# Local attention of a fused attention and MoE block: float32 probabilities and values, one 18-column product per block

## The chip, the cores and the metric

One core of a Trainium2 chip runs the whole block in one launch. The metric is the device time of one execution in microseconds (us), lower is better. The kernel before was timed three times: 429.98, 430.43 and 433.43 us, median 430.43.

## The reference, cut to what matters

Four sequences of 512 tokens with 128 features (16 heads of 8) go through a layer norm, then an attention block and a mixture of experts, whose results are added. Of the attention, linear attention and local attention are mixed by a gate. The change touches the local attention alone, and there the last two steps:

```python
qh, kh, vh = (t.reshape(B, S, 16, 8).transpose(0, 2, 1, 3) for t in (q, k, v))
# for each offset off = -32 .. 32: s = (qh . kh shifted by off) * scale + rel_bias[off + 64]; -inf outside
attn = softmax(scores, axis=0)          # over the 65 offsets
out  = sum over off of attn[off] * (vh shifted by off)
```

## The kernel before, in words

Every engine runs a program of its own, written out by hand; nothing orders it but the text and semaphores (`wait_ge`, `then_inc`). A wait stops its whole engine.

A batch (one sequence, b = 0 to 3) is cut into eight blocks of 64 queries, and each block sees 128 keys. Heads go in pairs, eight pairs a batch, so the local attention is a loop of 32 steps, n = 8 b + p. A step has two halves g of four blocks, 512 columns of PSUM each.

What a step does on each engine:

- TensorE (PE), for each g: `scores_for_exp` writes the transposed scores of the pair into one of three PSUM banks (lines L599 for the bias, L604 for keys and queries), and in the first three batches `scores_for_max` writes the scores of the pair that is two half batches ahead (L575, L578), of which only the row maxima are used. Then `values` of the step before (L621, L622), and then one of seven steps of the linear attention (`linear`: L643, L646, L650, L655, L658), transposes of the outputs (L629) or of the maxima (`negmax_rows`, L587), and parts of the projections for batches 2 and 3 (L522, L526, L532), the router's logits (L559) in batch 0 and gate products (L666 to L668) in batch 3.
- ScalarE (ACT): the exponential of each half twice from PSUM (L1124), once as float32 into `pe`, once as float16 into `p1`; buffers for two steps.
- GpSimd (POOL): `p2 = pe - p1`, the rest as a second float16 (L466). `values` multiplies `p1` and `p2` with `vaug`.
- VectorE (DVE): `take_max` (L1364), and `take_values` (L1431), which sums three partial products and takes them from PSUM.

`vaug` holds the values as three bfloat16 parts side by side, each with a column for the sum of the probabilities (1 in the first part, 0 in the others): 54 columns for a pair. The parts are made by ACT (`v_first`, `v_second`: L1003 to L1020) and POOL (`value_rest` L436, `value_third` L440) before the loop for batches 0 and 1, inside it for 2 and 3. The ones and zeros are set by two DVE memsets at the very start (L1303, L1304), ahead of the layer norm's statistics (L1223).

Queries and keys of a batch are split into three bfloat16 parts as well (high, middle, low) and spread by DMAs. For batches 2 and 3 ACT makes the high parts, POOL subtracts (L392, L396), DVE makes the middle parts at p = 4 (`mid_queries`, `mid_keys`), POOL the low ones; then SyncE (SP) issues twelve DMAs for queries and keys (L272, L257), and after them, in its queue, the negated maxima (`negmax_in`, L283) without which the next batch's first `scores_for_exp` doesn't start.

Behind the loop (from 206.5 us) come the gate, the projections and the experts.

Of the kernel before, what the change touches and what calls it, by code (L numbers as in the profile page):

```python
# [5 lines left out]
def attention_and_moe_block(nc, x, vecs, rows, w_loc, w_more, rel_t, b1_cols, b2, w1, w2,  # L6
# [3 lines left out]
    f32, f32r, bf16, f16 = mybir.dt.float32, mybir.dt.float32r, mybir.dt.bfloat16, mybir.dt.float16  # L10
# [3 lines left out]
    P = 128  # L14
# [27 lines left out]
    VW = SPLITS * 2 * VG  # L42
# [16 lines left out]
    with ctx:  # L59
# [43 lines left out]
        vres_01 = sw("vres_01", [P, 2, NBLK * P], f32)  # L103
# [35 lines left out]
        vres = [vres_01[:, 0, :], vres_01[:, 1, :], rt_room[:, :], lin_t[:, 2 * S:4 * S]]  # L139
# [4 lines left out]
        def sg(name, shape, dt):  # L144
# [42 lines left out]
            v_ps v1_done v32_done vres_done v2_done v3_done vaug_set  # L187
# [3 lines left out]
            st_ps p_done p1_done p2_done pv_ps pv_taken o_normed oT_ps oT_done  # L191
# [24 lines left out]
        vpart = lambda b, k: vaug[:, b, :, :, k * 2 * VG:(k + 1) * 2 * VG].rearrange("p i n (h c) -> p (i n) h c", h=2)[:, :, :, 0:HD]  # L216
# [131 lines left out]
        def _(pool):  # L348
# [84 lines left out]
            def value_rest(b):  # L433
                pool.wait_ge(s["v1_done"], b + 1)
                pool.wait_ge(s["v32_done"], b + 1)
                nc.gpsimd.tensor_tensor(heads(vres[b]), heads(vres[b]), vpart(b, 0), ALU.subtract).then_inc(s["vres_done"], 1)  # L436

            def value_third(b):
                pool.wait_ge(s["v2_done"], b + 1)
                nc.gpsimd.tensor_tensor(vpart(b, 2), heads(vres[b]), vpart(b, 1), ALU.subtract).then_inc(s["v3_done"], 1)  # L440

# [9 lines left out]
            value_rest(0)  # L451
            value_third(0)
            value_rest(1)
            value_third(1)
# [4 lines left out]
            for n in range(NPAIR * NB):  # L459
                for g in range(2):  # L460
                    c = slice(g * 512, (g + 1) * 512)
                    pool.wait_ge(s["p_done"], 2 * n + g + 1)
                    pool.wait_ge(s["p1_done"], 2 * n + g + 1)
                    if n >= 2 and g == 0:
                        pool.wait_ge(s["pv_ps"], n - 1)
# [18 lines left out]
                if b == 1:  # L484
                    if p == 1:
                        value_rest(2)
# [1203 lines left out]
```

## Time and profile before

| what | value |
| --- | --- |
| median of 3 runs | 430.43 us |
| profiled execution | 431.57 us, span 429.8 us |
| granted TensorE clock, mean | 0.941 |
| busy share of the span | PE 86%, PE loads 69%, DVE 73%, ACT 72%, POOL 34% |
| loop of 32 steps | 56.47 to 206.50 us |

Times in rows are microseconds from the span's start, unless ns stands there. PEld is the load of a stationary operand into the array; a float32 product is recorded as two loads and two matmuls. Matmul records overlap, so where PE is in its queue is read from the start of one load to the start of the next.

### The profile page before, as it was taken

The page shows a single profiled execution, that of the slowest core. Times are in us where ns is not written, and L with a number is a line of the kernel's source. Part 1 is how long each engine was busy: PE and PEld are TensorE (multiplying, and loading weights), DVE is VectorE, ACT ScalarE, POOL GpSimd, SP SyncE. Part 2 cuts the span into 40 slices and gives each one's busy share as a digit, 9 for nine tenths or more (in the row PEclk, how much of TensorE's full clock was granted, in tenths as well). Part 3 has the DMA queues.
Part 4 walks back from the last instruction along what each step waited for, and adds up shares of the span by engine and source line. Part 5 has one row for each costly group of instructions (what it writes and reads, how often), then busy time and mean ns, then how long its engine had stood idle before and what let it go on. Part 6 is the DMA issues. An engine that isn't in the chain of part 4 may idle for free. (4 is left out here: it accounts for less than half of the span.)

```text
span 429.8 us, 7196 instructions
## 1 busy us (share of the span) xinstructions
PE 371.5 (86%) x2610; PEld 295.0 (69%) x2610; DVE 313.0 (73%) x594; ACT 308.7 (72%) x470; POOL 145.7 (34%) x153
## 2 busy tenths in 40 slices
PE   1456589888884999897999999999999999999992
PEld 0243358786763788576468888888888888888882
DVE  3896947845884598858497868677786877878677
ACT  3287378956964599669858867778777878888860
POOL 6027656984899678645300101010100000000000
PEclk9995869989988699899889999999999999999998
DMA  8879100052005200120300112121121313131103
GB/s 175 157 178 226 41 5 4 0 157 71 6 2 153 75 6 7 33 73 1 103 2 2 50 42 81 49 76 48 45 79 51 98 49 98 44 100 47 31 3 98
DMA packets 24739, 27.56 MB, mean 64 GB/s; under 512 B 2352, under 2 KB 16169, under 8 KB 24696
## 3 DMA queue, kind: packets, MB, share of 16 engines
q1 hardware_dynamic: 24702, 27.10, 24.0%
q8 instruction: 21, 0.34, 0.4%
q14 instruction: 14, 0.11, 0.1%
q10 hardware_dynamic: 2, 0.00, 0.0%
HBM read 15.70 MB, written 1.11 MB: 39 GB/s over the span
## 5 line engine op out<-in xcount | busy, mean ns | idle before, releaser
L1616 DVE TENSOR_TENSOR hidl<-hid,hidh 128x1024 fp32r<-128x1024 f32 x64 | 77.9, 1224 | 46.3 <-ACT hidh L1181 24.9
L1178 ACT ACTIVATE hid<-ps,b1c 128x512 f32<-128x512 f32 x128 | 81.4, 682 | 31.3 <-PE ps L824 31.3
L466 POOL TENSOR_TENSOR p<-pe,p 128x512 f16<-128x512 f32 x64 | 77.3, 1218 | 34.3 <-ACT pe L1124 24.9
L1181 ACT ACTIVATE hidh<-hid 128x1024 fp32r<-128x1024 f32 x64 | 67.9, 1062 | 2.0
L1364 DVE TENSOR_REDUCE nm<-ps 128x4 f32<-128x512 f32 x64 | 43.1, 688 | 28.5 <-PE ps L578 28.2
L822 PE MATMUL ps<-hFh,w1h 128*128 128x512 f32 x128 | 52.0, 407 | 0.0
L1124 ACT ACTIVATE pe<-ps,small 128x512 f32<-128x512 f32 x64 | 44.2, 691 | 10.6 <-PE ps L604 10.3
L824 PE MATMUL ps<-hFh,w1l 128*128 128x512 f32 x128 | 50.2, 392 | 0.0
L823 PE MATMUL ps<-hFl,w1h 128*128 128x512 f32 x128 | 49.9, 390 | 0.0
L838 PE MATMUL ps<-hidh,w2h 128*128 128x512 f32 x128 | 49.9, 390 | 0.0
L840 PE MATMUL ps<-hidh,w2l 128*128 128x512 f32 x128 | 49.8, 389 | 0.0
L839 PE MATMUL ps<-hidl,w2h 128*128 128x512 f32 x128 | 49.8, 389 | 0.0
L1124 ACT ACTIVATE p<-ps,small 128x512 f16<-128x512 f32 x64 | 44.5, 695 | 0.0
L1431 DVE TENSOR_REDUCE ot<-ps 64x72 f32<-64x216 f32 x64 | 24.1, 377 | 19.9 <-PE ps L622 19.4
L599 PE MATMUL ps<-idr,bt_r 128*128 128x256 f32 x128 | 36.5, 369 | 2.4 <-DMA q_even<-mvz 2.3
L575 PE MATMUL ps<-bs,identh 128*128 128x512 bf16 x64 | 27.8, 434 | 11.3 <-DMA k<-ks 8.1
L503 POOL TENSOR_TENSOR xs<-xs,abn 128x512 f32<-128x512 f32 x4 | 5.3, 1334 | 89.1 <-ACT abn L1190 89.1
L621 PE MATMUL ps<-vaug,p 128*128 128x54 bf16 x256 | 19.5, 188 | 13.6 <-POOL p L466 13.1
L599 PEld LDWEIGHTS ps<-idr,bt_r 128*128 128x128 f32 x128 | 22.0, 209 | 8.8 <-issue 5.1
L824 PEld LDWEIGHTS ps<-hFh,w1l 128*128 128x128 f32 x128 | 24.0, 188 | 5.4
L840 PEld LDWEIGHTS ps<-hidh,w2l 128*128 128x128 f32 x128 | 24.0, 188 | 5.0
L839 PEld LDWEIGHTS ps<-hidl,w2h 128*128 128x128 f32 x128 | 24.0, 188 | 5.0
(266 smaller groups left out, 768.4 us busy)
## 6 DMA issues: line engine op xcount, KB each, us to landing
wb<-routing_scratch SPq DMA_DIRECT2D x32, 256.0 KB, 3.2
k<-ks SPq DMA_DIRECT2D x18, 128.0 KB, 2.5
w1r<-in_w SPq DMA_DIRECT2D x8, 256.0 KB, 4.1
w2r<-in_w SPq DMA_DIRECT2D x8, 256.0 KB, 4.4
q_even<-qz SPq DMA_DIRECT2D x6, 256.0 KB, 4.2
q_odd<-qz SPq DMA_DIRECT2D x6, 256.0 KB, 5.5
q_even<-qz SPq DMA_DIRECT2D x12, 128.0 KB, 2.4
q_odd<-qz SPq DMA_DIRECT2D x12, 128.0 KB, 2.4
```

Source lines behind the costliest of these rows:

```text
L466: nc.gpsimd.tensor_tensor(p2[:, n % 2, c], pe[:, n % 2, c], p1[:, n % 2, c], ALU.subtract).then_inc(s["p2_done"], 1)
L599: mm(bank[:, half * 256:(half + 1) * 256], bt_r[:, h, :], idr[:, :, :].rearrange("p a c -> p (a c)"), start=(half == 0), stop=False)
L822: mm(o, w1h[:, e % 2, w], hFh[:, c], start=True, stop=False)
L823: mm(o, w1h[:, e % 2, w], hFl[:, c], start=False, stop=False)
L824: mm(o, w1l[:, e % 2, w], hFh[:, c], start=False, stop=True).then_inc(s["h_ps"], 1)
L838: mm(o, w2h[:, e % 2, ch, :], hidh[:, u % 2, ch, :], start=(ch == 0), stop=False)
L839: mm(o, w2h[:, e % 2, ch, :], hidl[:, u % 2, ch, :], start=False, stop=False)
L840: last = mm(o, w2l[:, e % 2, ch, :], hidh[:, u % 2, ch, :], start=False, stop=(ch == NC - 1))
L1124: A(buf[:, n % 2, g * 512:(g + 1) * 512].rearrange("p (i a c) -> p i a c", a=2, c=BQ), src, ACT.Exp, bias=small[:, 1:2]).then_inc(s[done], 1)
L1178: A(hid[:, u % 2, ch, :], ps[:, ch, :], ACT.Gelu, bias=b1c[:, e * NC + ch:e * NC + ch + 1]).then_inc(s["hid_done"], 1)
L1181: A(hidh[:, u % 2, c, :], hid[:, u % 2, c, :], ACT.Copy).then_inc(s["hidh_done"], 1)
L1616: V.tensor_tensor(hidl[:, u % 2, c, :], hid[:, u % 2, c, :], hidh[:, u % 2, c, :].bitcast(f32), ALU.subtract).then_inc(s["hidl_done"], 1)
```

## The change

- `vaug` becomes float32 with 18 columns a pair (8 values and a one for each head); the halves and thirds and what made them (`value_rest`, `value_third`, `v_second`, the second copy in `v_first`, one of the two memsets) go.
- ACT makes one exponential a half, float32, into `pe`, now with buffers for three steps; POOL's subtraction goes.
- `values` makes one float32 product a block with `pe` as the stationary operand, 8 a step instead of 16.
- `take_values` becomes a copy.
- The middle parts of the queries and keys of batches 2 and 3 move from DVE to ACT (`mid_parts`, p = 4), POOL's waits for its own subtraction become others, and DVE's first split of expert weights moves from p = 6 to p = 7.

The diff, cut:

```diff
-    VW = SPLITS * 2 * VG
+    VW = 2 * VG
+    PE_RING = 3
...
-        p1 = sb("p1", [P, 2, 1024], f16, prob_ctx)
-        p2 = sb("p2", [P, 2, 1024], f16, prob_ctx)
-        pe = sb("pe", [P, 2, 1024], f32, prob_ctx)
+        pe = sb("pe", [P, PE_RING, 1024], f32, prob_ctx)
-        vaug = sw("vaug", [P, NB, NBLK, NPAIR, VW], bf16)
+        vaug = sw("vaug", [P, NB, NBLK, NPAIR, VW], f32)
...
             for n in range(NPAIR * NB):
-                for g in range(2):
-                    c = slice(g * 512, (g + 1) * 512)
-                    pool.wait_ge(s["p_done"], 2 * n + g + 1)
-                    pool.wait_ge(s["p1_done"], 2 * n + g + 1)
-                    if n >= 2 and g == 0:
-                        pool.wait_ge(s["pv_ps"], n - 1)
-                    nc.gpsimd.tensor_tensor(p2[:, n % 2, c], pe[:, n % 2, c], p1[:, n % 2, c], ALU.subtract).then_inc(s["p2_done"], 1)
...
                 for i in range(NBLK):
                     if i % 4 == 0:
-                        te.wait_ge(s["p2_done"], 2 * n + i // 4 + 1)
+                        te.wait_ge(s["p_done"], 2 * n + i // 4 + 1)
                     o = ps[:, 6, i * VW:(i + 1) * VW]
-                    c = slice(i * P, (i + 1) * P)
-                    mm(o, p1[:, n % 2, c], vaug[:, b, i, p, :], start=True, stop=False)
-                    last = mm(o, p2[:, n % 2, c], vaug[:, b, i, p, :], start=False, stop=True)
+                    last = mm(o, pe[:, n % PE_RING, i * P:(i + 1) * P], vaug[:, b, i, p, :], start=True, stop=True)
...
-                A(vpart(b, 0), heads(v_bank(b)), ACT.Copy).then_inc(s["v1_done"], 1)
-                A(vres[b], v_bank(b), ACT.Copy).then_inc(s["v32_done"], 1)
+                A(v_of(b), heads(v_bank(b)), ACT.Copy).then_inc(s["v_done"], 1)
...
-                    for buf, done in ((pe, "p_done"), (p1, "p1_done")):
-                        A(buf[:, n % 2, g * 512:(g + 1) * 512].rearrange("p (i a c) -> p i a c", a=2, c=BQ),
-                          src, ACT.Exp, bias=small[:, 1:2]).then_inc(s[done], 1)
+                    A(pe[:, n % PE_RING, g * 512:(g + 1) * 512].rearrange("p (i a c) -> p i a c", a=2, c=BQ),
+                      src, ACT.Exp, bias=small[:, 1:2]).then_inc(s["p_done"], 1)
...
+                if b + 2 < NB and p == 4:
+                    mid_parts(b + 2)
...
-            V.memset(va[:, :, 0:2, HD], 1.0).then_inc(s["vaug_set"], 1)
-            V.memset(va[:, :, 2:2 * SPLITS, HD], 0.0).then_inc(s["vaug_set"], 1)
+            V.memset(va[:, :, :, HD], 1.0).then_inc(s["vaug_set"], 1)
...
-                    last = V.tensor_reduce(ot[o:o + 64, :, p, :], src[:, :, half, :, :], AX.X, ALU.add)
+                    last = V.tensor_copy(ot[o:o + 64, :, p, :], src[:, :, half, :])
```

PE's queue at the first `values`, in step n = 1 of batch 0 (names: `idr`, `bt_r` the bias; `k`, `q_even` keys and queries of the batch; `bs`, `q_odd` those for the maxima). Before:

```order
L599 MATMUL ps<-idr,bt_r 128x256 [waits p1_done]
L599 MATMUL ps<-idr,bt_r 128x256
L604 MATMUL ps<-q_even,k 128x2x64 x4
L575 MATMUL ps<-bs,identh 128x512 [waits max_taken]
L578 MATMUL ps<-k,q_odd 128x128 x4
L621 MATMUL ps<-vaug,p 128x54 [waits p2_done,v3_done]
L622 MATMUL ps<-vaug,p 128x54
```

Now:

```order
L570 MATMUL ps<-idr,bt_r 128x256 [waits p_done]
L570 MATMUL ps<-idr,bt_r 128x256
L575 MATMUL ps<-q_even,k 128x2x64 x4
L546 MATMUL ps<-bs,identh 128x512 [waits max_taken]
L549 MATMUL ps<-k,q_odd 128x128 x4
L591 MATMUL ps<-vaug,pe 128x18 [waits p_done,v_done]
L591 MATMUL ps<-vaug,pe 128x18 x3
```

The place in the queue is the same; the 54-column products, whose wait is for POOL (`p2_done`), have become half as many of 18 columns, whose wait is for ACT (`p_done`), and no operand has two bytes.

ACT's queue in step p = 4 of batch 0 (`kvs` is the linear attention's state, `qz` and `ks` the parts of queries and keys, `rt_room` and `lin_t` hold the float32 values before they are split). Before:

```order
L1124 ACTIVATE pe<-ps,small 128x512 [waits p2_done,st_ps]
L1124 ACTIVATE p<-ps,small 128x512
L1073 ACTIVATE kvs<-ps 128x129 [waits lin_ps]
L1010 ACTIVATE vaug<-ps 128x32x2x8 [waits v_ps]
L1011 ACTIVATE lin_t<-ps 128x512
L1124 ACTIVATE pe<-ps,small 128x512 [waits pv_ps,p2_done,st_ps]
```

Now:

```order
L1080 ACTIVATE pe<-ps,small 128x512 [waits st_ps]
L1034 ACTIVATE kvs<-ps 128x129 [waits lin_ps]
L978 ACTIVATE vaug<-ps 128x64x8 [waits v_ps]
L967 ACTIVATE qz<-qk_0 64x8x64 [waits left_made]
L967 ACTIVATE qz<-qk_0 64x8x64
L968 ACTIVATE ks<-qk_0 128x512
L1080 ACTIVATE pe<-ps,small 128x512 [waits pv_ps,st_ps]
```

The second exponential and the float32 copy are gone, the wait for POOL too, and the three middle parts stand behind `kvs`, which waits for PE's L650 of the same step.

DVE's queue at the very start (`mvz` and `vaug` are tiles that are set once, `st` the statistics of the tokens `xs`). Before:

```order
L1301 MEMSET mvz 12x2048
L1303 MEMSET vaug 128x256x2
L1304 MEMSET vaug 128x256x4
L1306 TENSOR_SCALAR small<-vec 128x1 [waits vecs_in]
L1223 BN_STATS st<-xs 128x6 [waits x_in0]
```

Now:

```order
L1255 MEMSET mvz 12x2048
L1257 MEMSET vaug 128x512
L1259 TENSOR_SCALAR small<-vec 128x1 [waits vecs_in]
L1177 BN_STATS st<-xs 128x6 [waits x_in0]
L1177 BN_STATS st<-xs 128x6 x3
```

Two memsets of 512 and 1024 two-byte elements a partition have become one of 512 four-byte elements, ahead of the statistics.

## Rows read from the trace of the kernel before

**Rows 1.** The page's costliest groups: busy us, mean ns; idle before, releaser.
```profile
L466 POOL TENSOR_TENSOR p<-pe,p 128x512 f16<-128x512 f32 x64 | 77.3, 1218 | 34.3 <-ACT pe L1124 24.9
...
L1124 ACT ACTIVATE pe<-ps,small 128x512 f32<-128x512 f32 x64 | 44.2, 691 | 10.6 <-PE ps L604 10.3
...
L621 PE MATMUL ps<-vaug,p 128*128 128x54 bf16 x256 | 19.5, 188 | 13.6 <-POOL p L466 13.1
```

**Rows 2.** Busy time by stretch, batches 0 and 2 of the loop, and all four.
```profile
core 0: us, PE busy (x) PEld busy (x) DVE busy (x) ACT busy (x) POOL busy (x), PEclk, DMA share, GB/s
56.47:97.24 40.77, 37.83 (x403) 31.97 (x403) 24.55 (x49) 31.37 (x56) 30.95 (x31) 0.90 0.16 46
...
140.32:170.20 29.88, 29.19 (x362) 24.42 (x363) 23.63 (x48) 24.26 (x44) 21.55 (x25) 0.89 0.09 27
...
sum 150.03, PE 130.09 PEld 104.17 DVE 102.57 ACT 114.66 POOL 111.03; mean PE 32.52 PEld 26.04 DVE 25.64 ACT 28.66 POOL 27.76
```

**Rows 3.** Timeline of PE's loads in one step: start, us.
```profile
70.95 0.30 PEld L599 LDWEIGHTS ps<-idr,bt_r 128*128 128x128 f32 x2
...
71.48 0.10 PEld L575 LDWEIGHTS ps<-bs,identh 128*128 128x128 bf16 x1
...
71.93 0.10 PEld L621 LDWEIGHTS ps<-vaug,p 128*128 128x128 f16 x1
...
72.36 0.97 PEld L646 LDWEIGHTS ps<-wm,hA 128*128 128x128 f32 x8
```

**Rows 4.** The same view in batch 3, 512-column products.
```profile
184.84 0.19 PEld L667 LDWEIGHTS ps<-lin_t,wm 128*128 128x128 f32 x1 [0.24 <-issue]
...
185.69 0.19 PEld L668 LDWEIGHTS ps<-win_t,wm 128*128 128x128 f32 x1 [0.24 <-issue]
```

**Rows 5.** The same view at the end of batch 0.
```profile
93.28 0.42 PEld L658 LDWEIGHTS ps<-ident,lt 128*128 128x128 f32 x4
93.67 3.65 PEld L559 LDWEIGHTS ps<-wm,hF 128*128 128x128 f32 x32
```

**Rows 6.** Timeline of PE's loads and of DVE, first step of batch 1.
```profile
99.62 0.30 PEld L643 LDWEIGHTS ps<-hA,wm 128*128 128x128 f32 x2
102.68 0.30 PEld L522 LDWEIGHTS ps<-hA,wloc 128*128 128x128 f32 x2 [2.77 <-issue]
...
100.04 0.76 DVE L1431 TENSOR_REDUCE ot<-ps 64x72 f32<-64x216 f32 x2
```

**Rows 7.** Timeline of SP's queue and of PE's loads, end of batch 1.
```profile
128.80 3.80 SPq L272 DMA_DIRECT2D q_odd<-qz  x6
...
140.32 0.50 PEld L599 LDWEIGHTS ps<-idr,bt_r 128*128 128x128 f32 x2 [2.66 <-DMA q_even<-mvz]
```

**Rows 8.** Timeline of DVE at the start.
```profile
5.94 0.48 DVE L1303 MEMSET vaug<- 128x512 bf16 x1 [1.95 <-issue]
9.94 0.91 DVE L1304 MEMSET vaug<- 128x1024 bf16 x1 [3.52 <-issue]
...
10.51 1.62 DVE L1223 BATCH_NORM_STATS2 st<-xs 128x6 f32<-128x128 f32 x8
```

**Rows 9.** DMA issues from 1.7 us, the second batch's tokens: KB, us to landing.
```profile
xs<-in_x SPq DMA_DIRECT2D x1, 256.0 KB, 3.4
```

**Rows 10.** Busy time by stretch before the loop; DMA share is the last but one.
```profile
20.00:24.00 4.00, 4.00 (x13) 1.99 (x12) 3.93 (x19) 2.95 (x6) 0.00 (x0) 1.00 0.00 1
24.00:35.00 11.00, 3.22 (x29) 3.03 (x28) 9.62 (x23) 8.84 (x14) 3.83 (x4) 0.81 1.03 236
```

**Rows 11.** Timeline of PE, the first product of the local attention.
```profile
35.31 0.58 PE L575 MATMUL ps<-bs,identh 128*128 128x512 bf16 x1 [8.10 <-DMA k<-ks]
```

**Rows 12.** Timeline of DVE before the loop: two pairs of operations of one size.
```profile
18.74 2.28 DVE L1314 TENSOR_TENSOR win_t<-lin_t,qlT 128x2048 f32<-128x2048 f32 x1
...
42.99 0.18 DVE L1372 CAST nms<-nm 128x32 bf16<-128x32 f32 x1
...
46.01 2.88 DVE L1492 TENSOR_TENSOR bt_r<-win_t,bt_r 64x2048 fp32r<-64x2048 f32 x1
...
53.49 1.22 DVE L1372 CAST nms<-nm 128x32 bf16<-128x32 f32 x1
```

More of the change, by code:

```diff
@@ L7, in attention_and_moe_block @@
                             routing_scratch, out):
-    f32, f32r, bf16, f16 = mybir.dt.float32, mybir.dt.float32r, mybir.dt.bfloat16, mybir.dt.float16
+    f32, f32r, bf16 = mybir.dt.float32, mybir.dt.float32r, mybir.dt.bfloat16
     ALU, ACT, AX = mybir.AluOpType, mybir.ActivationFunctionType, mybir.AxisListType
@@ L472, in _ @@
                 if b + 2 < NB:
-                    if p in (2, 4):
-                        pool.wait_ge(s["p2_done"], 2 * n + 2)
+                    if p == 2:
+                        pool.wait_ge(s["residual_cols"], 1)
+                        pool.wait_ge(s["negmax_split"], h + 2)
                     if p == 2:
@@ L1008, in v_first_half @@
                 i = slice(k * NBLK // 2, (k + 1) * NBLK // 2)
-                dst = vaug[:, b, i, :, 0:2 * VG].rearrange("p i n (h c) -> p (i n) h c", h=2)[:, :, :, 0:HD]
-                A(dst, heads(ps[:, 7, :]), ACT.Copy).then_inc(s["v1_done"], 1)
-                A(vres[b][:, k * S:(k + 1) * S], ps[:, 7, :], ACT.Copy).then_inc(s["v32_done"], 1)
+                dst = vaug[:, b, i, :, :].rearrange("p i n (h c) -> p (i n) h c", h=2)[:, :, :, 0:HD]
+                A(dst, heads(ps[:, 7, :]), ACT.Copy).then_inc(s["v_done"], 1)
             def residual(b):
@@ L1016, in residual @@
                     A(xs[:, t, :], xs[:, t, :], ACT.Identity, bias=st[:, t, 15:16], scale=st[:, t, 13:14]).then_inc(s["residual_made"], 1)
-            def v_second(b):
-                act.wait_ge(s["vres_done"], b + 1)
-                A(vpart(b, 1), heads(vres[b]), ACT.Copy).then_inc(s["v2_done"], 1)
             act.wait_ge(s["ident_made"], 2)
@@ L1110, in _ @@
                     if n == 0 and g == 0:
-                        act.wait_ge(s["v3_done"], 1)
                         act.wait_ge(q_in[1][0], 16 * NTERM)
-                    if n == 1 and g == 0:
                         act.wait_ge(s["z_ready"], NT)
                         act.wait_ge(s["zT_done"], NT)
-                    if n >= 2:
-                        act.wait_ge(s["p2_done"], 2 * n - 3 + g)
-                        if g == 0:
-                            act.wait_ge(s["pv_ps"], n - 1)
+                    if n >= PE_RING and g == 0:
+                        act.wait_ge(s["pv_ps"], n - PE_RING + 1)
                     if g == 1 and n % NPAIR == 3:
@@ L1132, in _ @@
                     v_first_half(*V_SLOTS[p])
-                if b == 1 and p == 2:
-                    v_second(2)
-                if b == 1 and p == 6:
-                    v_second(3)
+                if b + 2 < NB and p == 4:
+                    mid_parts(b + 2)
                 if p == 5:
```

58 lines of the change are left out of this document (16 added, 42 removed).

## Prediction, made before the changed kernel ran

> **What bounds the kernel now.** The page's costliest groups come first: who waits for whom. In the loop the values products of PE waited 13.6 us, nearly all of it for POOL's subtraction (L466); POOL in turn waited for the exponential `pe` of ACT, 64 times 0.69 us, and subtracts for 1.2 us twice a step [rows 1]. So the step's chain is two exponentials on ACT, a subtraction on POOL, values on PE. The table of windows by batch then says how full each engine is: in the 150.0 us of the four batches PE's loads are busy 104, DVE 103, ACT 115, POOL 111 [rows 2]. None is full; the granted clock is 0.90 and 0.89 in the two batches shown.
>
> How much room PE has decides this change, and overlapping records don't tell it. In the timeline of PE's loads one block's start to the next block's start is its price where nothing waits [rows 3]: bias, keys and queries of a half (L599, L604) 70.95 to 71.48 = 0.53; maxima of a half (L575, L578) 71.48 to 71.93 = 0.45; the sixteen 54-column values products 71.93 to 72.36 = 0.43, that is 0.027 each. Eight float32 loads take 0.97 from the start of the first to the end of the last, one alone 0.19 (the one row [rows 4] has of that), so (0.97 - 0.19)/7 = 0.111 a load, and a float32 product with two loads 0.223. With 8 moving columns instead of 128 it is the same: (3.65 - 0.19)/31 = 0.112 [rows 5]. A group of four transposes takes 93.28 to 93.67 = 0.39 [rows 5], a float32 product of 512 columns 184.84 to 185.69 = 0.85 [rows 4].
>
> The loop's stream on PE, counted from the code: 48 halves with maxima x 0.98 and 16 without x 0.53 = 55.5; 96 small float32 products (64 of the linear attention, 16 of window values, 16 of logits) x 0.223 = 21.4; 17 of 512 columns x 0.85 = 14.5; 17 groups of transposes x 0.39 = 6.6; 31 values steps x 0.43 = 13.3 (the last one stands behind the loop). Together 111.3. The loop is 150.0, so 38.7 are waits and low clock.
>
> **Values: the term that costs.** Eight float32 products instead of sixteen two-byte ones: 8 x 0.223 = 1.78 a step for 0.43, so +1.35, in 31 steps +41.8. The stream grows to 153.1, more than the whole loop takes now. The price is that of [rows 5], whose shape (128 x 128 float32 stationary, 8 moving columns) is next to this one; the bounds are 0.20 (less for a shorter overlap) and 0.25 a product, -5 to +6 in the sum, and I don't expect to see the ends.
>
> **What is freed.** ACT loses 2 x 0.69 a step and POOL 2 x 1.2 [rows 1]. Neither is the bound any longer once PE streams without a break, so this gives back only the waits in the 38.7: a half's exponential has a whole half of PE's queue (0.98 or more) plus the step's extras as its cover, and the value products wait for it alone. DVE's 103 and ACT's 115 - 31 x 1.39 = 72 lie well below 153. `take_values` as a copy is off the path.
>
> **Waits that stay.** I keep three.
> - Low clock in the first batch: 0.90 of 40.77 is a loss of 4.1 [rows 2]; PE comes as late out of the wait before it as now, but has less idle time later; half, 2.1 (bounds 0 and 4.1).
> - First step of batch 1: from L643 to the gate's first product 3.06 pass, of which L643 is 0.54 by its neighbours; PE waits there for DVE, whose two `take_values` take 0.76 [rows 6]. The copy of a third of the elements saves about 0.5 of that, by the elements: 2.0 stay (bounds 0 and 2.5).
> - The DMA chain into batch 2: from SP's issue for the queries of batch 2 to the first product of that batch 11.5 pass (128.80 to 140.32), and PE stood 2.66 [rows 7]. After the change PE streams p = 0 to 4 up to the state of the linear attention (L650): 5 x (1.96 + 1.78) = 18.7, and 8.0 of extras by the prices above. Then `kvs` and its semaphores 0.5, the middle parts now on ACT, two of them before the queries can go (1.4, at the 0.69 of an operation of this size), and POOL's two low ones at 1.2, 2.4: 31.0. With 11.5 the batch's first product can't start before 42.5. The stream of the batch is 8 x 3.74 + 9.7 = 39.6 (9.7 of the 42.5 of extras that the four batches share), so PE waits 2.9 (bounds 0, if ACT's and POOL's part overlaps, and 6). Queued behind the three middle parts on ACT is the second exponential of p = 4, which comes some 2.1 later; PE's values wait for it, with a step of 3.74 as cover, so nothing is added. Behind the twelve DMAs in SP's queue stand the negated maxima, as before; they are in the 11.5.
> - For batch 1's own parts, made ahead of the loop, and batch 3's, I add nothing. POOL's new waits (for the split maxima instead of its own subtraction) stand in a queue that has 77 us less to do [rows 1], and the split of expert weights that DVE does a step later is wanted behind the loop only.
>
> Loop: 153.1 + 2.1 + 2.0 + 2.9 = 160.1, +10.1.
>
> **The start.** DVE's two memsets end at 6.42 and 10.85; the second shows 0.91 busy behind 3.52 of "issue", so as time it is 4.43 for 1024 elements, the first 3.99 to 6.42 = 2.43 for 512; the statistics start at 10.51, within the records' overlap, right behind [rows 8]. Now one memset of 512 four-byte elements stands there: it takes between its record 0.48 and 2.43, so the statistics can start at 6.4 or somewhat sooner. The tokens don't hold them: the second batch's were issued at 1.77 and land 3.4 later, at 5.2 [rows 9]. So everything behind DVE moves by about 4.1. Between that and the loop lie DMAs: between 20 and 24 their share is 0.00, then 1.03 [rows 10], so they are idle for four microseconds and then full, and the spread of keys and queries, which the first product waited 8.10 for at 35.31 [rows 11], can move up by those 4 (bounds 0 and 4.3). Further, POOL's work on values is gone: an operation of 2048 columns took 2.28 alone and 2.88 with POOL's beside it, a cast 0.18 and 1.22 [rows 12]; I take back 0.6 and 1.0. Start: -5.6, bounds -1 and -6.5.
>
> **Behind the loop** only the last step's values are longer, 1.35, and no longer wait for POOL, about 1: +0.3 (bounds -1 and +1.4). The experts don't change.
>
> **Sum.** The profiled execution is 431.57 for a span of 429.8. +10.1 - 5.6 + 0.3 = +4.8 gives 436.4; its time stands 1.14 above the median of the runs, so about 435.2 beside 430.43. I say 435.0.
>
> **Rivals.**
> - The clock. In the batch after the DMA wait the granted clock is 0.89 of 29.88, a loss of 3.3: 6.6 us of it ran at the lower of the two levels (1.2 GHz), though PE's loads are busy for 24 us, and what stood ahead of it was the 2.66 of waiting [rows 2, 7]. If the wait stays at 2.9, the fall can stay, and now PE is the bound, so the 3.3 are lost in full: 438.5. Against it: the wait is no longer preceded by small ones. Chance 0.12.
> - The start stays. If the float32 memset takes as long as both two-byte ones (the same bytes as 1024 elements of them, 4.43) the statistics start 2 us later than I put them, and if the DMAs into the loop don't move with DVE at all, -5.6 becomes -1.6: 439.2. For it: the second memset's time goes by elements or by bytes, the rows can't say. Chance 0.09.
> - Cheap small products, the other side: not slower. If a float32 product of 18 columns streamed at the two-byte ones' 0.027 a load, eight of them would be 8 x 2 x 0.027 = 0.43, as now, the stream would stay at 111, and what is freed on ACT and POOL would come through: POOL's 13.6 of waiting goes [rows 1] and more behind it, until the DMA chain is the limit (31.0 - 5 x 1.35 + 11.5 = 35.8 against a batch's stream of 39.6 - 8 x 1.35 = 28.8, a wait of 7.0, and perhaps 3 of the same into batch 1): 111.3 + 2.1 + 2.0 + 7.0 + 3 = 125.4 for the loop, 435.2 - (160.1 - 125.4) = 400.5. It decides at a load of some 0.10: below that the term of +41.8 sinks under the freed waits. Against it stand both rows with 0.111 and 0.112 [rows 3, 5]. Chance 0.06. The Trainium skill has a rule that would bring this about: the page "TensorE: Matmul & The Clock Gate", section "Back-to-back issue gap", puts products of 1 to 64 columns at about 60 cycles, an issue floor of 25 ns. By that rule the time would be this rival's; for two-byte products the trace agrees (0.027), for float32 with 8 columns it doesn't (0.112).
> - Waits shorter than I keep them (the DMA chain hidden, no cold start): 7.0 less in the loop, 428. Chance 0.07, of which 0.04 falls below the bound of faster.
>
> **How the numbers follow.** The forecast, 435.0, has 0.66; its own range is 429.5 to 439.5 by the bounds of waits and start. One per cent, 4.3 us, is about what a measurement of this kernel tells from no change: the borders are 426.1 and 434.7. Faster: 0.06 + 0.04 = 0.10. Same: 0.32 of the forecast's 0.66, 0.03 of shorter waits, 0.02 and 0.01 of the two slow rivals = 0.38. Slower: 0.34 + 0.10 + 0.08 = 0.52. The range from 428 to 441 takes in the forecast and the two slow rivals and leaves out the cheap products and the outer ends, some 0.18.
>
> **What would show it.** The value products: 512 float32 loads at 0.11 each from start to start, and blocks of 1.8 a step. PE's waits in the loop below 10, where they and the low clock were 38.7; a loop of about 160, with a gap of some 3 at the first product of batch 2. DVE's statistics at about 6.4, the first product of the local attention at about 31, the loop at about 51 instead of 56.5. I am wrong if a load is below 0.10; if the chain to batch 2 is much longer because ACT's middle parts come late; or if waits of the step survive next to a PE that has no room left, in which case the loop reaches 170.

## The result and the profile after

The changed kernel takes 453.6 us (median of 4 runs, 452.3 to 457.0) beside 430.2 (429.3 to 433.4) for the kernel before: a ratio of 1.054, 95% interval 1.046 to 1.062. It is slower, as forecast, but by 23 us instead of 5, and outside the range of 428 to 441. The profiled execution took 454.43 us for a span of 452.6. Where one execution of a version took over 1.5% longer than its fastest, the median and the ratio below are those of the others.

The page's costliest groups answer to [rows 1]: POOL's subtraction is gone, ACT has 64 exponentials instead of 128, and the values stand in the list with 512 float32 loads.

```profile
L591 PE MATMUL ps<-vaug,pe 128*128 128x18 f32 x512 | 66.0, 273 | 0.0
L591 PEld LDWEIGHTS ps<-vaug,pe 128*128 128x128 f32 x512 | 64.8, 205 | 0.5 <-issue 0.5
L1080 ACT ACTIVATE pe<-ps,small 128x512 f32<-128x512 f32 x64 | 42.6, 684 | 35.7 <-PE ps L575 35.6
```

The value products wait for nobody (0.0 where [rows 1] had 13.6), and ACT waits 35.6 us for PE. The bound has gone to PE. The busy times by batch, as in [rows 2], say the same and one thing more:

```profile
core 0: us, PE busy (x) PEld busy (x) DVE busy (x) ACT busy (x) POOL busy (x), PEclk, DMA share, GB/s
49.76:95.84 46.08, 46.08 (x404) 41.09 (x403) 20.45 (x46) 21.50 (x37) 10.45 (x15) 0.92 0.19 54
95.84:143.34 47.50, 44.80 (x368) 37.74 (x368) 22.26 (x51) 21.55 (x37) 10.44 (x15) 0.86 0.14 40
143.34:189.36 46.02, 46.02 (x362) 40.56 (x363) 21.41 (x49) 16.47 (x28) 3.13 (x9) 0.78 0.06 18
189.36:227.57 38.21, 38.21 (x310) 32.08 (x309) 18.13 (x67) 19.48 (x37) 1.28 (x1) 1.00 0.10 30
```

PE is busy for all of the batches but 2.7 us, the other engines for less than half, and the granted clock is 0.86 and 0.78 in the two batches in the middle. The loop lasts from 49.76 to 227.57, 177.8 us. The timeline of PE's loads in a step answers to [rows 3]:

```profile
56.62 0.43 PEld L549 LDWEIGHTS ps<-k,q_odd 97*128 97x128 bf16 x4
57.01 1.86 PEld L591 LDWEIGHTS ps<-vaug,pe 128*128 128x128 f32 x16
58.80 0.30 PEld L497 LDWEIGHTS ps<-hA,wloc 128*128 128x128 f32 x2
```

A step's values take 57.01 to 58.80 = 1.79 us where 1.78 was forecast, so the surplus is somewhere else. The same view in the next batch:

```profile
99.51 3.54 PEld L591 LDWEIGHTS ps<-vaug,pe 128*128 128x128 f32 x16
102.93 0.55 PEld L612 LDWEIGHTS ps<-hA,wm 128*128 128x128 f32 x2
105.39 0.28 PEld L493 LDWEIGHTS ps<-hA,wloc 128*128 128x128 f32 x1 [1.91 <-issue]
...
140.25 0.51 PEld L627 LDWEIGHTS ps<-ident,lt 128*128 128x128 f32 x4
143.34 0.29 PEld L570 LDWEIGHTS ps<-idr,bt_r 128*128 128x128 f32 x1 [2.58 <-DMA q_even<-mvz]
```

The same block takes 3.42 there (99.51 to 102.93), nearly twice as long, with nothing waited for inside. The two waits that the prediction kept are there in their size: 1.91 behind L612, and 2.58 for the DMAs into batch 2. Windows laid around these places show the granted clock (PEclk, the last number but two, as a share of 2.4 GHz):

```profile
83.09:90.33 7.24, 7.24 (x73) 6.91 (x71) 3.64 (x10) 2.36 (x4) 1.14 (x5) 1.00 0.66 185
90.33:95.84 5.51, 5.51 (x35) 5.51 (x34) 0.29 (x2) 0.60 (x1) 0.00 (x0) 0.63 0.54 158
95.84:108.87 13.03, 12.67 (x53) 8.98 (x54) 3.39 (x7) 3.83 (x6) 0.00 (x0) 0.50 0.01 4
...
143.34:163.01 19.67, 19.67 (x100) 16.25 (x101) 5.68 (x12) 6.29 (x11) 0.00 (x0) 0.50 0.12 35
163.01:179.87 16.86, 16.86 (x168) 15.71 (x166) 9.42 (x18) 7.18 (x14) 0.93 (x4) 0.99 0.01 4
```

The clock falls to 1.2 GHz inside the router's logits (90.33 to 95.84, 16 products of 8 columns), where PE has been busy without a break for more than 7 us, and it stays there to 108.9; it is low again from 143.0, where the DMA wait ends, to 163.5, with PE busy for all of 19.67 us. In the trace's clock record the low stretches in the loop last 3.4, 17.1 and 20.5 us.

The start answers to [rows 8, 11]. DVE's one memset, the statistics, the second operation behind them, and PE's first product of the local attention (this one from PE's timeline):

```profile
4.43 0.48 DVE L1257 MEMSET vaug<- 128x512 f32 x1 [0.43 <-issue]
...
4.78 1.62 DVE L1177 BATCH_NORM_STATS2 st<-xs 128x6 f32<-128x128 f32 x8
...
7.11 1.36 DVE L1182 TENSOR_SCALAR st<-st 128x8 f32<-128x8 f32 x1
...
31.04 0.58 PE L546 MATMUL ps<-bs,identh 128*128 128x512 bf16 x1 [8.06 <-DMA k<-ks]
```

The statistics begin 5.7 us earlier, the first product 4.3, the loop 6.7. A part of the 5.7 is lost at once: the operation at 7.11 took 0.17 in the kernel before (at 12.85); now it stands for 1.36, beside a memset of POOL's from 7.06 to 8.44.

### The profile page after: what moved, and what is told of

The parts are those of the page before. It is cut to its first block and busy times, and to the rows that moved or that the text cites. A ratio compares the mean times of both kernels' runs of the same rounds, so it can differ in the third digit from the quotient of the medians.

```text
span 452.6 us, 6950 instructions
## 1 busy us (share of the span) xinstructions
PE 417.8 (92%) x2610; PEld 343.5 (76%) x2610; DVE 291.4 (64%) x587; ACT 269.8 (60%) x402; POOL 51.8 (11%) x81
## 5 line engine op out<-in xcount | busy, mean ns | idle before, releaser
L591 PE MATMUL ps<-vaug,pe 128*128 128x18 f32 x512 | 66.0, 273 | 0.0
L591 PEld LDWEIGHTS ps<-vaug,pe 128*128 128x128 f32 x512 | 64.8, 205 | 0.5 <-issue 0.5
L1080 ACT ACTIVATE pe<-ps,small 128x512 f32<-128x512 f32 x64 | 42.6, 684 | 35.7 <-PE ps L575 35.6
L1384 DVE COPY ot<-ps 64x72 f32<-64x72 f32 x64 | 14.8, 231 | 50.0 <-PE ps L591 49.5
L807 PEld LDWEIGHTS ps<-hidh,w2h 128*128 128x128 f32 x128 | 24.0, 188 | 5.0
L792 PEld LDWEIGHTS ps<-hFl,w1h 128*128 128x128 f32 x128 | 24.1, 189 | 4.5
```

The costliest lines, as they stand in the source:

```text
L591: last = mm(o, pe[:, n % PE_RING, i * P:(i + 1) * P], vaug[:, b, i, p, :], start=True, stop=True)
L792: mm(o, w1h[:, e % 2, w], hFl[:, c], start=False, stop=False)
L807: mm(o, w2h[:, e % 2, ch, :], hidh[:, u % 2, ch, :], start=(ch == 0), stop=False)
```

## Experiments

Theory C says that PE's clock falls and stays low when the stream is float32 loads with few moving columns, even if PE never stands; its rival W says that waits alone do it. Both were tried in the changed kernel. Beside them, the price of the loads and the start were taken apart. Times are medians; the kernel before stood at 429.8 to 430.2 beside all of them. The low stretches given for a run are those of its one profiled execution.

**More columns in the value products.**

```diff
-                    o = ps[:, 6, i * VW:(i + 1) * VW]
-                    last = mm(o, pe[...], vaug[:, b, i, p, :], start=True, stop=True)
+                    o = ps[:, 6, i * 64:(i + 1) * 64]
+                    c0 = min(VW * p, NPAIR * VW - 64)
+                    last = mm(o, pe[...], vaug[:, b, i, :, :].rearrange("p n c -> p (n c)")[:, c0:c0 + 64], start=True, stop=True)
...
```

> The changed kernel, with 64 moving columns in each value product instead of 18 (the pair's 18 and its neighbours', written side by side into the bank; only the 18 are taken), so the same 512 float32 loads and nothing else moved. Theory C (the granted clock falls and stays low where PE's stream is float32 loads with few moving columns, though PE never stands): the blocks of values stay at 1.78 us at the full clock, the low stretches of 17.1 and 20.5 us in the loop shrink to what the kernel before had there (3.4 and 10.2), the loop goes from 177.8 to about 165, the time from 453.6 to about 441. Theory W (the waits of some 2 to 3 us at the first steps of batches 1 and 2 make the clock fall, and how long it stays low has nothing to do with the columns): the low stretches stay, 451 to 455.

Measured: 445.7 us, ratio 1.036 (1.029 to 1.042). The low stretches are 10.2 and 10.2 us, the loop 170.3. The windows over them:

```profile
96.00:106.20 10.20, 9.76 (x39) 6.72 (x37) 3.38 (x7) 2.80 (x5) 0.00 (x0) 0.50 0.11 30
106.20:140.40 34.20, 32.67 (x323) 29.18 (x320) 18.87 (x44) 18.50 (x33) 10.44 (x15) 1.00 0.18 50
140.40:150.60 10.20, 9.39 (x42) 7.53 (x42) 3.09 (x6) 1.55 (x3) 0.00 (x0) 0.50 0.27 79
```

More columns in the same loads made the kernel 7.9 us faster. W can't say that; C holds for how long the clock stays low. C had expected 3.4 and 10.2 us and a time of 441; that the clock falls at the two places all the same C alone doesn't explain.

**One rounding to float16.**

```diff
-        vaug = sw("vaug", [P, NB, NBLK, NPAIR, VW], f32)
+        vaug = sw("vaug", [P, NB, NBLK, NPAIR, VW], f16)
...
-        pe = sb("pe", [P, PE_RING, 1024], f32, prob_ctx)
+        pe = sb("pe", [P, PE_RING, 1024], f16, prob_ctx)
...
```

> The changed kernel with probabilities and values as single float16 (one exponential, one two-byte product of 18 columns a block; less precise than the reference asks of the split). Isolates the price of the float32 loads: values 0.22 us a step instead of 1.78, stream 155 - 50 = 105 us. Loads are the whole price: loop 120 to 130, the waits of the DMA chain into batches 1 and 2 now show (5 to 8 each), the time 400 to 410 (DVE's memset of two-byte columns gives 2 of the start back). If one exponential, the copy and the moved middle parts cost something of their own, the time stays above 420.

Measured: 403.4 us, ratio 0.939 (0.934 to 0.944), loop 128.3. Probabilities and values are rounded once here; the lines left out add unused tiles that keep the places in memory. The values block goes from 58.81 to 59.05:

```profile
58.81 0.31 PEld L593 LDWEIGHTS ps<-vaug,pe 128*128 128x128 f16 x8
59.05 0.30 PEld L499 LDWEIGHTS ps<-hA,wloc 128*128 128x128 f32 x2
...
125.71 0.50 PEld L572 LDWEIGHTS ps<-idr,bt_r 128*128 128x128 f32 x2 [7.23 <-DMA q_even<-mvz]
```

That is 0.24 us a step for 1.79, so a two-byte product costs 0.030 where a float32 one costs 0.223. Taken together, the rest of the change costs nothing: with cheap products the kernel is 27 us faster than before. The third rival of the prediction, which gave such products 400.5, is within 3 us of this, its wait for the DMAs into batch 2 (7.0) beside 7.23.

**One load a product.** The same two tiles as float32r.

```diff
-        vaug = sw("vaug", [P, NB, NBLK, NPAIR, VW], f32)
+        vaug = sw("vaug", [P, NB, NBLK, NPAIR, VW], f32r)
...
-        pe = sb("pe", [P, PE_RING, 1024], f32, prob_ctx)
+        pe = sb("pe", [P, PE_RING, 1024], f32r, prob_ctx)
...
```

> The changed kernel with probabilities and values as float32r, which makes one load and one pass a product instead of two (rounded operands, less precise). The price goes by the loads: 8 x 0.111 = 0.89 us a step, stream 155 - 28 = 127, loop 140 to 148 with waits and low clock, the time 415 to 425. If the time of a float32 product is not in its loads, it stays above 440.

Measured: 421.9 us, ratio 0.981 (0.975 to 0.986), loop 145.8; eight loads in place of sixteen take 61.49 to 62.38 = 0.89:

```profile
61.49 0.97 PEld L591 LDWEIGHTS ps<-vaug,pe 128*128 128x128 f32 x8
62.38 0.97 PEld L615 LDWEIGHTS ps<-wm,hA 128*128 128x128 f32 x8
```

The price goes by the loads, at 0.111 each.

**The DMA wait taken away.** ACT's middle parts stand one step earlier, where their inputs are ready.

```diff
-                if b + 2 < NB and p == 4:
+                if b + 2 < NB and p == 3:
                     mid_parts(b + 2)
```

> The changed kernel with the middle parts of queries and keys a step earlier on ACT (at the end of p = 3 instead of behind the state at p = 4, where they waited 3.8 us with their inputs ready). The DMA chain into batch 2 moves 3 us ahead and PE's wait of 2.7 there goes, in both theories. W: with the wait goes the low stretch of 20.5 us behind it, 2.7 + 10 = 12.7 less: 441. C: the clock falls there or later all the same, only the wait goes and a part of the stretch: 447 to 451.

Measured: 443.8 us, ratio 1.032 (1.022 to 1.042). The wait and the 20.5 us of low clock behind it are gone, 9.8 us by the medians:

```profile
94.60:115.10 20.50, 19.20 (x104) 14.98 (x105) 5.98 (x14) 7.27 (x12) 0.00 (x0) 0.58 0.00 1
115.10:216.94 101.84, 101.84 (x933) 89.35 (x933) 55.81 (x153) 50.23 (x90) 14.89 (x25) 1.00 0.13 37
```

A stretch of 3.4 us stays behind the logits, and one of 13.7 from the wait at the first step of batch 1 on, which is still 2.10. So W holds for the fall at batch 2.

**Both waits taken away.** On top, DVE adds the logits' bias at the head of its step.

```diff
+                    if b == 1 and p == 0:
+                        dve.wait_ge(s["logit_ps"], 1)
+                        V.tensor_tensor(logit[:, :, :], ...).then_inc(s["logit_made"], 1)
                     if i4 == 2 and turn:
                         negmax_rows(h + 1)
...
                     if p == 0 and b >= 1:
                         normalise(b - 1)
-                    if b == 1 and p == 0:
...
```

> The changed kernel with both long waits of PE's stream taken away, each by work that comes earlier: the middle parts at the end of p = 3 (as in the run before), and DVE's addition of the logits' bias, for which the projection of batch 3's queries stands at the first step of batch 1, at the head of that step instead of behind the maxima, the values and the normalisation. Full-clock stream 155 us. W (only waits make the clock fall): no low stretch in the loop but the one it enters with, loop about 158, time 432 to 435. C (columns as well): the low stretch that begins inside the router's logits (91.8 to 108.9 in the changed kernel), ahead of any wait, stays in part, the one of batch 2 is gone: 437 to 442.

Measured: 444.6 us, ratio 1.033 (1.028 to 1.038), slower than both expected and no gain on the run before. These are the plainest rows of the study:

```profile
88.00:94.10 6.10, 6.10 (x63) 5.77 (x61) 2.66 (x8) 2.46 (x4) 0.93 (x4) 1.00 0.30 86
94.10:111.20 17.10, 17.10 (x77) 13.83 (x78) 3.87 (x8) 4.01 (x6) 0.00 (x0) 0.50 0.06 17
111.20:217.53 106.33, 106.33 (x982) 93.37 (x980) 57.95 (x159) 53.31 (x96) 14.84 (x25) 1.00 0.12 36
```

PE is busy for the whole 6.10 us ahead and the whole 17.10 us of the stretch, and its clock falls and stays down. W falls here as the only cause: in the whole loop PE is busy for 165.54 of 165.54 us. What stood right ahead of the fall were a step's values (18 columns), four transposes (128) and the first of the logits (8).

**No waits and more columns**, 64 in the values, as above, and 32 in the logits.

```diff
-                    last = mm(ps[:, 7, t * E:(t + 1) * E], ..., wm[:, M_GATE:M_GATE + E], ...)
+                    last = mm(ps[:, 7, t * 32:(t + 1) * 32], ..., wm[:, M_GATE + E - 32:M_GATE + E], ...)
...
```

> The run before with 64 moving columns in each value product and 32 in each of the router's logits (the surplus columns are weights that stand beside, and nobody takes them), so the same loads and no stretch of few columns. C: no low stretch at the logits either, loop 155 to 158, 3 to 7 us faster than the run before where that has one, 432 to 435. W: no difference to the run before, whatever its time.

Measured: 435.6 us, ratio 1.012 (1.005 to 1.019), 9.0 us faster than with few columns. A stretch of 10.2 us stays behind the logits (17.1 without the columns), where C had expected none:

```profile
95.60:105.80 10.20, 10.20 (x43) 7.67 (x42) 3.09 (x6) 3.30 (x5) 0.00 (x0) 0.50 0.01 2
```

**No waits and 128 columns** in both. The blocks' windows overlap in the bank, so that each next product writes over the last one's surplus; the last block of a step has fewer than 128 columns left.

```diff
-                    o = ps[:, 6, i * VW:(i + 1) * VW]
+                    o0 = VW * p + NPAIR * VW * i
+                    w = min(P, NBLK * NPAIR * VW - o0)
+                    o = ps[:, 6, i * 54:i * 54 + w]
...
-                for t in range(NT):
-                    last = mm(ps[:, 7, t * E:(t + 1) * E], ..., wm[:, M_GATE:M_GATE + E], ...)
+                for t in reversed(range(NT)):
+                    last = mm(ps[:, 7, t * 24:t * 24 + P], ..., wm[:, M_GATE + E - P:M_GATE + E], ...)
...
```

> The run without the two waits, with 128 moving columns in each value product and in each of the router's logits (results of the surplus columns are overwritten or not taken). A float32 load still takes 0.111 from start to start with 128 columns in the linear attention, so the stream stays at 155. C: more columns, fewer low stretches than with 64 and 32 (where one of 10.2 us stood at the logits): none in the loop, 430 to 434. If that stretch has another cause than columns, 436 to 438 as there; if 128 columns cost more than the loads hide, the blocks of values grow beyond 1.8 us and the time beyond 440.

Measured: 436.2 us (434.1 to 440.2), ratio 1.015 (1.010 to 1.021). The profiled execution has no low stretch behind the loop's first 3.4 us, and a step's values take 56.97 to 58.75 = 1.78, with seven times the columns:

```profile
54.30:90.30 36.00, 36.00 (x347) 32.50 (x346) 17.96 (x41) 19.51 (x34) 10.46 (x15) 1.00 0.19 53
90.30:207.21 116.91, 116.91 (x1071) 102.45 (x1070) 62.01 (x168) 57.60 (x103) 14.84 (x25) 1.00 0.13 38
...
56.97 1.86 PEld L593 LDWEIGHTS ps<-vaug,pe 128*128 128x128 f32 x16
58.75 0.30 PEld L497 LDWEIGHTS ps<-hA,wloc 128*128 128x128 f32 x2
```

(The last two are from the timeline of PE's loads.) The loop lasts 157.5 us: this is the changed kernel as the prediction had summed it, without the waits and at the higher clock. The profiled execution is the fastest of the four. The median lies above the 430 to 434 that C expected, and is no better than with 64 and 32 columns.

**128 columns, both waits back.**

> The changed kernel with 128 moving columns in values and logits, both waits as they were (2.2 at the first step of batch 1, 2.7 ahead of batch 2). If few columns alone make the clock fall: no low stretch in the loop behind its first 3.4, the waits cost 5, 440 to 442. If the waits make it fall too: low stretches behind both or behind the one of batch 2, of 3 to 10 us, 442 to 448.

Measured: 437.5 us, ratio 1.019 (1.011 to 1.027), less than either theory expected. The profiled execution took 446.2 and is not in the median; its loop began 5 us later than in the run without waits. It has no low stretch at the logits and behind the first wait, and one of 6.8 us from the end of the wait ahead of batch 2:

```profile
95.00:104.50 9.50, 8.84 (x79) 7.67 (x77) 3.34 (x8) 2.60 (x5) 0.30 (x2) 1.00 0.34 98
138.70:141.00 2.30, 0.39 (x4) 0.15 (x2) 0.44 (x2) 0.60 (x1) 0.10 (x1) 1.00 0.29 85
141.00:147.80 6.80, 6.37 (x34) 5.63 (x35) 1.39 (x2) 1.38 (x2) 0.00 (x0) 0.50 0.40 115
...
141.43 0.50 PEld L570 LDWEIGHTS ps<-idr,bt_r 128*128 128x128 f32 x2 [2.58 <-DMA q_even<-mvz]
```

(The last is from the timeline of PE's loads.) One profiled execution is a thin base, since the low stretches change from one execution to the next. Every execution has a mean granted clock on record, and 2 x (1 - clock) x span gives the time that it spent at the lower level, the parts ahead of the loop and behind it included:

| version | low clock in each execution, us |
| --- | --- |
| changed kernel | 58 to 67 |
| 64 columns | 41 to 44 |
| middle parts early | 41 to 47 |
| no waits | 41 to 51 |
| no waits, 64 and 32 columns | 22 to 34 |
| no waits, 128 columns | 22 to 37 |
| 128 columns, both waits | 22 to 30 (34 in the profiled one) |

With 18 columns, then, both are causes: without the wait ahead of batch 2 the clock doesn't fall there, and with no wait at all it falls at the logits. How long it stays low goes by the columns, 20.5 and 10.2 us behind the same wait with 18 and 64, 17.1 and 10.2 us without waits. With 128 columns it is not shown that a wait makes the clock fall: in the profiled run with 128 columns and no waits 23 us of low clock lie outside the loop, so the two executions with waits that have 22 in all leave next to none for it.

**The memsets put elsewhere.** In the kernel before, the two memsets of `vaug` on POOL behind its own sets, and, in another run, as two ACT copies of a column of ones, the second with scale 0:

```diff
-            V.memset(va[:, :, 0:2, HD], 1.0).then_inc(s["vaug_set"], 1)
-            V.memset(va[:, :, 2:2 * SPLITS, HD], 0.0).then_inc(s["vaug_set"], 1)
+            nc.gpsimd.memset(va[:, :, 0:2, HD], 1.0).then_inc(s["vaug_set"], 1)
+            nc.gpsimd.memset(va[:, :, 2:2 * SPLITS, HD], 0.0).then_inc(s["vaug_set"], 1)
```

```diff
+            A(va[:, :, 0:2, HD], vl[:, 0, P:P + 1]..., ACT.Copy).then_inc(s["vaug_set"], 1)
+            A(va[:, :, 2:2 * SPLITS, HD], vl[:, 0, P:P + 1]..., ACT.Copy, scale=0.0).then_inc(s["vaug_set"], 1)
             root(0, 0)
```

> The kernel before with nothing changed but the place of the two memsets of the value tile's ones and zeros: on POOL behind its own sets, where it idles from 8.4 to 28.9 us, instead of DVE ahead of the layer norm's statistics. The changed kernel's loop starts 6.7 us earlier than the one before. If the memsets are the cause (theory: 6.0 of memset time, of which the tokens' landing at 5.2 lets 4 to 5 count, and the DMAs behind can move up), DVE's statistics start near 5 instead of 10.5, the loop 4 to 5 us earlier, 425 to 426. If the loop's start depends on POOL's value parts or on DMAs instead, the time stays at 429 to 431.

> The kernel before with the ones and zeros of the value tile written by ACT (two copies of a broadcast column, ahead of its first square root) instead of DVE's two memsets. In the run with POOL's memsets a DVE operation that takes 0.17 stood for 5.89 us while POOL's long memset ran, and so the gain went. ACT's copies show nothing of the kind: DVE's statistics start near 4, the loop 4 to 5 us earlier than in the kernel before (near 52), the time 425 to 426.5. If the start hangs on something else than DVE's queue, 429 to 431 again.

Measured: 431.4 us on POOL, ratio 1.002 (0.999 to 1.005), and 428.6 on ACT, 0.998 (0.996 to 1.001). The statistics begin at 3.95 and 3.94, as expected, but neither run reached the 425 to 426.5 that was expected with it. With POOL, timelines of DVE and POOL:

```profile
9.48 5.89 DVE L1218 TENSOR_SCALAR st<-st 128x8 f32<-128x8 f32 x1
...
10.47 4.86 POOL L383 MEMSET vaug<- 128x1024 bf16 x1
```

With ACT, timelines of ACT and DVE:

```profile
5.93 4.96 ACT L1030 ACTIVATE vaug<-vl 128x1024 bf16<-128x1024 f32 x1
...
12.53 0.21 DVE L1215 RECIPROCAL st<-st 128x8 f32<-128x8 f32 x1 [5.58 <-ACT st L948]
```

The 1024 two-byte zeros take 4.4 to 5.0 us on each of the three engines (4.43 on DVE, [rows 8]). While POOL wrote them a DVE operation on 8 columns stood until they ended (15.37 and 15.33); on ACT the square root stood behind them and DVE waited 5.58 for it. These two runs moved the cost and so tell nothing of what it is worth.

**The slow memset put back.** In the version with 128 columns and no waits, 1024 zeros that stand apart are set behind DVE's memset, of two bytes in one run and of four in the other:

```diff
             V.memset(va[:, :, :, HD], 1.0).then_inc(s["vaug_set"], 1)
+            V.memset(spare[:, 0:3072].bitcast(bf16).rearrange("p (i c) -> p i c", c=6)[:, :, 5], 0.0)
```

> The run with 128 columns and no waits (loop from 49.69 us, 436.2 us), with a second memset on DVE behind the first at the start: 1024 two-byte zeros that stand apart, into a spare tile. If DVE's memset sets the start: it takes 4.4 to 4.9 us, the statistics begin at 8.5 to 9.7 instead of 4.8, the loop 3.5 to 4.5 later, 440. If POOL's value work was the cause of the 6.7, the loop's start stays within 1 us.

> The same with 1024 zeros of four bytes that stand apart. If the slow memset goes by elements or by instructions, 4.4 us as in the run before and the loop 4 later; if what is slow is the single two-byte element, 1 us and the loop 0.5 to 1 later, 436.5 to 437.

Measured: 437.1 and 436.2 us, beside 436.2 for the version without a second memset, so the times alone show no cost. The timeline of DVE with two bytes:

```profile
7.40 0.91 DVE L1260 MEMSET spare<- 128x1024 bf16 x1 [2.49 <-issue]
...
8.05 1.62 DVE L1179 BATCH_NORM_STATS2 st<-xs 128x6 f32<-128x128 f32 x8
```

and with four:

```profile
5.35 0.91 DVE L1260 MEMSET spare<- 128x1024 f32 x1 [0.44 <-issue]
...
6.16 1.62 DVE L1179 BATCH_NORM_STATS2 st<-xs 128x6 f32<-128x128 f32 x8
```

The statistics come at 8.05 and 6.16 instead of 4.78. So the two-byte memset cost 3.3 us and the four-byte one, with the same record of 0.91, 1.4: what is slow is the two-byte element that stands alone. In the two-byte run the first product moved by 2.1 (33.15 for 31.00) and the loop by 2.6 (52.29 for 49.69), where 3.5 to 4.5 was expected. DVE's next reciprocal moved by 2.1 as well (10.92 for 8.81), since the operation on 8 columns, which stands for 1.34 beside POOL's memset in the version without, comes too late for that here and takes 0.17. The four-byte run's loop began at 52.82, since its first product waited 10.25 for the DMAs where the base waited 8.04; for the loop's start it can't be read.

**POOL's work put back.** In the same version, four subtractions of 1024 columns on POOL where the kernel before makes its value parts.

```diff
             normed(3)
+            for k in range(4):
+                link(nc.gpsimd.tensor_tensor(spare[:, 0:1024]..., xs[:, 0:8, :], xs[:, 0:8, :], ALU.subtract))
```

> The same base with four subtractions of 1024 float32 columns on POOL ahead of the loop, where the kernel before has its value parts (results go into a spare tile). If POOL beside DVE sets the rest of the 6.7: DVE's operations from 41 to 50 us are slower and the loop starts 1 to 2.5 later, 437 to 439. If not, 49.7 again.

Measured: 441.4 us, ratio 1.025 (1.019 to 1.032), above the 437 to 439 expected. Here too the DMAs came late, for no reason that was found. PE's first product, and a cast of DVE's beside POOL's added work (41.38 to 49.29):

```profile
37.25 0.59 PE L548 MATMUL ps<-bs,identh 128*128 128x512 bf16 x1 [14.61 <-DMA k<-ks]
...
45.55 1.75 DVE L1331 CAST nms<-nmr 128x32 bf16<-128x32 f32 x1
```

From the first product to the loop it is 58.30 - 37.25 = 21.05 us, where the base has 49.69 - 31.00 = 18.69 and the kernel before 56.47 - 35.31 = 21.16 [rows 2, 11]. Of these 2.4 us more, the cast, which takes 0.18 in the base, has 1.6. The rest is not POOL's for certain: the granted clock there is 0.66, 0.84 and 0.74 in the three.

**Versions for speed.** The float16 run with the middle parts and the logits' bias earlier and the ones set by POOL; the same with the ones set by ACT and 128 columns in the logits; and the kernel before with ACT's copies and the logits' bias earlier.

> A version for speed: the float16 run (403.4 us) with the middle parts a step earlier, the addition of the logits at the head of the step, and the memset of the ones on POOL. The waits for the DMA chains that showed there (5.4 us before batch 2 in the float32r run, of the same kind here) shrink by 3 each, the wait at the logits goes, the start gains 2: 390 to 396. If the step chain of exponential and values is now what bounds the loop, it stays above 398.

> The fast float16 version with ACT writing the ones (nothing on POOL or DVE at the start) and 128 moving columns in the logits: DVE's statistics are not held by POOL any more, 2 to 3 us earlier; the low stretch of 6.8 us at the logits shrinks by 3 or stays. 391 to 396 against 397.9.

> The kernel before (probabilities in two halves, values in thirds, as they were) with ACT writing the ones and zeros and DVE's addition of the logits at the head of its step. The start gives 4 to 5, the wait of 2.5 at the first step of batch 1 goes, of which the DMA chain into batch 2 takes some back: 422 to 425. If the time is set by the chain of POOL's subtractions there, the second edit gives nothing: 425 to 427.

Measured: 397.9 us, ratio 0.924 (0.919 to 0.929); 396.9, ratio 0.921 (0.917 to 0.926); 429.3, ratio 0.996 (0.993 to 0.999). The second is the fastest kernel here, 33 us below the kernel before. The first two are short of the 390 to 396 that was expected; the DMA chain into batch 2 still stops PE's loads for 5.2 us in both, where the shorter stream hides less of it. The third was expected at 422 to 425 and gave next to nothing; its loop starts at 55.4, as late as in the ACT run (55.9).

## Why the prediction was off, step by step

The profiled execution took 454.4 us where the sum gave 436.4: 18.0 too much. The loop holds 17.7 of them (177.8 for 160.1), the start -1.1 (6.7 earlier instead of 5.6), the part behind the loop +1.4 (225.0 for 223.3, a difference of 1.7 where 0.3 was forecast; what the rest is was not taken apart).

- **What bounds, and the price of the values: right.** A block takes 1.79 (forecast 1.78), at 0.111 a load, and PE is the bound: the values wait 0.0. The stream of 153.1 is borne out by the run with 128 columns and no waits: its loop is 157.5 with a first low stretch of 3.4, which costs half, so 155.8. The run with 18 columns and no waits gives the same by another way: 165.5 less half of 3.4 and 17.1 is 155.3.
- **What is freed: right.** The values' wait for POOL is gone (0.0 for 13.6) and nothing more came back; with cheap products the change as a whole gives 27 us.
- **Waits that stay: right in two of three.** The wait behind L612 was put at 2.0 and took 1.9 (102.93 to 105.39 = 2.46, less 0.54), the DMAs into batch 2 at 2.9 and took 2.6.
- **The step that failed is the other of the three, "Low clock in the first batch: half, 2.1".** It stood for the low clock of the whole loop; the other batches were put at nothing, except for 3.3 in batch 2 as a rival. The loop's 177.8, less 155.8 of stream and 4.5 of waits, leaves 17.5 for the clock. In the kernel before the low stretches lasted 3.4 to 10.2 us. In the changed kernel two last 17.1 and 20.5 us, PE is busy for all but 0.7 of them, and with the first 3.4 they cost 17.5, a little less than half of their 41.0, since the first wait lies inside one. The runs show why: with the new products, loads with few columns, the clock comes back late (20.5 and 10.2 us behind the same wait with 18 and 64 columns) and falls without any wait (17.10 us at 0.50 in the run without waits). The Trainium skill, page "TensorE: Matmul & The Clock Gate", section "HAM oscillation — how this bites in real kernels", explains such falls by waits for DMAs between short bursts of products. The fall at batch 2 agrees, as it went with its wait of 2.58; the fall at the logits does not, with PE busy for all of the 17.10 us and for the 6.10 ahead.
- **The start: right in mechanism, 1.1 too small.** The statistics came 5.7 earlier, because the memset took 0.9 and not the 2.43 that the forecast allowed; 1.2 of it went in the operation that stood beside POOL's memset, which the forecast didn't count, and the first product came 4.3 earlier. That this is near the forecast 4.0 is in part luck. From the first product to the loop 2.4 were saved (forecast 1.6). The two DVE operations that the forecast named take 2.29 and 0.18 now, so they give the 1.6; the other 0.8 stays open, and the granted clock there is 0.84 for 0.74. The runs that put the memset and POOL's work back agree, with one profiled execution each; the two that moved the memsets first seemed to speak against it.
- **The rivals.** The start that stays didn't come. The cheap small products came in the float16 run, with nearly the time given for them. The clock as a rival had one of the two places, batch 2, and put 3.3 there; a stretch of 20.5 us at half the clock is some 10.

What stays open: why in the profiled executions the version with 64 and 32 columns has a fall at the logits and that with 128 has none, and whether the columns of the values or those of the logits decide it, was not taken apart further; nor were 128 columns timed with waits often enough to say what a wait does there. What made the DMAs ahead of the loop late in four of the profiled runs (first product at 33.6 to 37.3 for 31.0) was not found.

## What to carry to other kernels

Price a small float32 product by its two loads and not by its columns: at 18 columns it cost 0.223 us, seven times a two-byte one, and taking work off two engines that wait for each other brings little when the price of it makes a third the bound. When a change makes PE the bound, count the granted clock as a term of its own: in this kernel a stream of loads with few columns was held at 1.2 GHz for 17.1 us with PE busy all the time, and more columns in the same loads, useless ones even, gave 7.9 to 9.0 us back. Since the low stretches change from one execution to the next, set the mean clock of every execution beside the stretches of the profiled one. When work is moved to another engine to see what it costs, look first whether it costs the same there and who stands behind it.

## What was not expected of the hardware

- Float32 products with 128 moving columns took no longer from load to load than with 18 (1.78 and 1.79 us for eight), and the kernel with them was faster by way of the clock (8.4 us, 436.2 for 444.6).
- Writing two-byte elements that stand 18 bytes apart took 4.4 to 5.0 us for 1024 a partition on DVE, POOL and ACT alike, while the record says 0.91 on DVE; two-byte ones 12 bytes apart took 3.3 on DVE, four-byte ones 12 bytes apart 1.4. The Trainium skill, page "VectorE: DVE Perf Modes", section "Zero memsets can be issued as uint32 (trn2)", counts one cycle an element whatever the type; the records of 0.91 in both runs agree, the time to the next instruction does not.
- While POOL wrote them, a DVE operation on 8 columns that takes 0.17 us took 5.89. The Trainium skill, page "SBUF — State Buffer", section "Who interferes with whom", tells of a port pair that one of the two holds for a whole instruction. The row agrees that DVE's operation ended with POOL's (15.37 and 15.33); it had begun at 9.48 beside the memset before that one and stood through the change from one to the other.
